# An embedding-interaction kernel: chunk sizes of 18, 32 and 14 samples, and one load of x per chunk

### What does this kernel compute?

```python
# ids: [512, 39]; tables: 39 of [rows, 16]; W0: [39*39, 128]; W1: [39*64, 128]; all float32
e = stack([tbl_f[ids[:, f]] for f in range(39)], axis=1)          # [512, 39, 16]
z0 = einsum('bid,bjd->bdij', e, e).reshape(512, 16, 39 * 39)
cur0 = relu(einsum('bdk,kl->bld', z0, W0))                        # [512, 128, 16]
next_h, direct0 = split(cur0, 2, axis=1)
z1 = einsum('bid,bjd->bdij', e, next_h).reshape(512, 16, 39 * 64)
cur1 = relu(einsum('bdk,kl->bld', z1, W1))
z = sum(concat([direct0, cur1], axis=1), axis=-1)                 # [512, 192]
h = concat([z, dense_ctx], axis=1)                                # [512, 208]
h = relu(h @ W_top1 + b_top1); h = relu(h @ W_top2 + b_top2)
y = h @ W_top3                                                    # [512, 1]
```

### What was edited?

The chunks have 18 samples, then fifteen times 32, then 14: 17 chunks. Every chunk's instructions are as wide as the chunk. Chunk 0 takes 6 gathers in place of 11, the last chunk 5. The first `zeros` matmuls are 11 in place of 18. `pick(1)` and layer 0 of chunk 1 stand after the fifth unit of layer 1 of chunk 0, `pick(2)` and layer 0 of chunk 2 ahead of layer 1 of chunk 1, and `pick(3)` ahead of layer 1 of chunk 2. From chunk 4 on each chunk has its own table in DRAM and its own five index loads, into one of four slots of `x`; five gathers of the chunk after it stand between the last gather of a chunk and its loads. The dense layers run for 498 samples early and for 14 at the end. The diff, cut to its core; the other lines put `WIDTHS[c]`, `GATHERS[c]`, `SIZES[c]` and `FIRST[c]` in the place of the constants, skip the two stores of the left-over samples for the last chunk, and lay out the ids to fit:

```diff
-SB = NC // D
-CH = B // SB
-
+
+SIZES = [18] + [32] * 15 + [14]
+CH = len(SIZES)
+FIRST = [sum(SIZES[:c]) for c in range(CH)]
+WIDTHS = [D * size for size in SIZES]
...
-GATHERS = 10
 PICKED = 4
-PICK_GATHERS = 11
-IDS = PICKED * PICK_GATHERS + (CH - PICKED) * GATHERS
+GATHERS = [6, 11, 11, 11] + [10] * 12 + [5]
+IDS = sum(GATHERS)
+IDS_AT = [sum(GATHERS[:c]) for c in range(CH)]
 TAIL_P = PARTS * F
 TAIL_F = 4
-TAIL_ROWS = GATHERS
+TAIL_ROWS = 10
...
-L0_AT = 3
-AHEAD = 4
+L0_AT = [5, 0] + [3] * (CH - 3)
+AHEAD = 5
 ES = 3
-WARM_UP = 18
+WARM_UP = 11
 RING = 4
-XS = 2
-PC = 2 * NC
+XS = 4
 H1, H2 = 512, 256
 M1, M2 = H1 // P, H2 // P
 DENSE = 16
-LATE = B - SB
+LATE = FIRST[CH - 1]
...
-        e = sb("e", [P, ES, PICK_GATHERS * D])
-        x_pair = [None, None] + [nc.dram_tensor(f"x_pair{m}", [FR, PC], F32, kind="Internal").ap()
-                           for m in range(2, CH // 2)]
-        x = sb("x", [P, XS, POS, PC])
+        e = sb("e", [P, ES, max(GATHERS) * D])
+        x_rows = [nc.dram_tensor(f"x_rows{c}", [FR, WIDTHS[c]], F32, kind="Internal").ap()
+                  if c >= PICKED else None for c in range(CH)]
+        x = sb("x", [P, XS, POS, NC])
...
         def unit0(c, k):
-            return k if c == 0 else U0 + (c - 1) * (U0 + U1) + L0_AT + k
+            return k if c == 0 else U0 + (c - 1) * (U0 + U1) + L0_AT[c - 1] + k
 
         def unit1(c, k):
-            return U0 + c * (U0 + U1) + k + (U0 if k >= L0_AT and c + 1 < CH else 0)
+            return U0 + c * (U0 + U1) + k + (U0 if c + 1 < CH and k >= L0_AT[c] else 0)
 
         def x_at(c):
-            m, first = c // 2, c % 2 * NC
-            return x[:, m % XS, :, first:first + NC]
-
-        def ids_at(c):
-            return c * PICK_GATHERS if c < PICKED else PICKED + c * GATHERS
-
+            return x[:, c % XS, :, 0:WIDTHS[c]]
+
+        def has_tail(c):
...
+            return PARTS * GATHERS[c] < SIZES[c]
...
-            def load_pair(m):
-                for c in (2 * m, 2 * m + 1):
-                    pool.wait_ge(x_stored[c % ES], stored_of(c))
-                pool.wait_ge(prod_ready, unit1(2 * (m - XS) + 1, U1 - 1) + 1)
+            def load_x(c):
+                pool.wait_ge(x_stored[c % ES], stored_of(c))
+                if c >= XS:
+                    pool.wait_ge(prod_ready, unit1(c - XS, U1 - 1) + 1)
                 for a in range(POS):
                     pool.indirect_dma_start(
-                        out=x[:, m % XS, a, :], out_offset=None, in_=x_pair[m][0:F, :],
+                        out=x_at(c)[:, a, :], out_offset=None, in_=x_rows[c][0:F, :],
                         in_offset=bass.IndirectOffsetOnAxis(ap=index_sb[:, a:a + 1], axis=0),
-                    ).then_inc(x_in[m % XS][a], 16)
+                    ).then_inc(x_in[c % XS][a], 16)
 
             pool.wait_ge(ids_in, 32)
-            for n, cols in enumerate((slice(0, PICK_GATHERS), slice(PICK_GATHERS, IDS))):
+            for n, cols in enumerate((slice(0, GATHERS[0]), slice(GATHERS[0], IDS))):
                 nc.gpsimd.tensor_tensor(rows_sb[:, cols], ids_sb[:, cols], starts_sb[:, cols],
                                         ALU.add).then_inc(rows_ready, 1)
                 pool.wait_ge(rows_ready, n + 1)
                 if n == 0:
-                    gather(0, 0, PICK_GATHERS)
-            gather(1, 0, PICK_GATHERS)
-            gather(2, 0, PICK_GATHERS)
-            gather(3, 0, PICK_GATHERS)
-            gather(4, 0, GATHERS)
+                    gather(0, 0, GATHERS[0])
+            for c in range(1, PICKED + 1):
+                gather(c, 0, GATHERS[c])
+            gather(PICKED + 1, 0, AHEAD)
             pool.wait_ge(index_in, 16)
-            gather(5, 0, GATHERS)
-            gather(6, 0, AHEAD)
-            for m in range(2, CH // 2):
-                load_pair(m)
-                for c in (2 * m + 2, 2 * m + 3):
-                    if c < CH:
-                        gather(c, AHEAD if c % 2 == 0 else 0, GATHERS)
-                if 2 * m + 4 < CH:
-                    gather(2 * m + 4, 0, AHEAD)
+            for c in range(PICKED, CH):
+                load_x(c)
+                if c + 1 < CH:
+                    gather(c + 1, AHEAD, GATHERS[c + 1])
+                if c + 2 < CH:
+                    gather(c + 2, 0, AHEAD)
...
             for c in range(CH):
-                if 2 <= c + 1 < PICKED:
-                    pick(c + 1)
+                if c == 2:
+                    pick(3)
                 for k in range(U1):
-                    if k == L0_AT and c == 0:
-                        pe.wait_ge(x_ready[1], POS)
-                    if k == L0_AT and c + 1 < CH:
+                    if c + 1 < CH and k == L0_AT[c]:
+                        if c < 2:
+                            pick(c + 1)
+                            pe.wait_ge(x_ready[c + 1], POS)
                         for k0 in range(U0):
                             contract0(c + 1, k0)
                     contract1(c, k)
...
             take_x(0)
             take_h(0)
-            take_x(1)
             for c in range(CH):
                 if c + 1 < CH:
+                    if c + 1 < PICKED:
+                        take_x(c + 1)
                     take_h(c + 1)
-                    if 2 <= c + 2 < PICKED:
-                        take_cur1(c)
-                        take_x(c + 2)
-                        continue
                 else:
                     act.wait_ge(mlp_in, MLP_IN)
...
-                    elif c % 2 == 0:
-                        dve.wait_ge(x_in[c // 2 % XS][a], loaded_of(c // 2))
+                    else:
+                        dve.wait_ge(x_in[c % XS][a], loaded_of(c))
...
-                    if k == L0_AT and c + 1 < CH:
+                    if c + 1 < CH and k == L0_AT[c]:
```

More of the change, by code:

```diff
@@ L171, in unit0, with loaded_of @@
         def unit0(c, k):
-            return k if c == 0 else U0 + (c - 1) * (U0 + U1) + L0_AT + k
+            return k if c == 0 else U0 + (c - 1) * (U0 + U1) + L0_AT[c - 1] + k
         def unit1(c, k):
-            return U0 + c * (U0 + U1) + k + (U0 if k >= L0_AT and c + 1 < CH else 0)
+            return U0 + c * (U0 + U1) + k + (U0 if c + 1 < CH and k >= L0_AT[c] else 0)
         def x_at(c):
-            m, first = c // 2, c % 2 * NC
-            return x[:, m % XS, :, first:first + NC]
-        def ids_at(c):
-            return c * PICK_GATHERS if c < PICKED else PICKED + c * GATHERS
+            return x[:, c % XS, :, 0:WIDTHS[c]]
+        def has_tail(c):
+            return PARTS * GATHERS[c] < SIZES[c]
         def gathered_of(c):
-            return 16 * sum(PICK_GATHERS if n < PICKED else GATHERS for n in range(c % ES, c + 1, ES))
+            return 16 * sum(GATHERS[c % ES:c + 1:ES])
         def stored_of(c):
-            return X_STORED * len([n for n in range(c % ES, c + 1, ES) if n >= PICKED])
-        def loaded_of(m):
-            return 16 * (m // XS)
+            return 16 * sum(PARTS + (2 if has_tail(n) else 0) for n in range(c % ES, c + 1, ES) if n >= PICKED)
+        def loaded_of(c):
+            return 16 * len([n for n in range(c % XS, c + 1, XS) if n >= PICKED])
         def spread_of(c):
             return H_IN * (c // 2 + c % 2)
-        X_STORED = 16 * (PARTS + 2)
         H_IN = 16 * 2
@@ L211, in _ @@
                 sp.wait_ge(gathered[c % ES], gathered_of(c))
-                rows = x_pair[c // 2][:, c % 2 * NC:(c % 2 + 1) * NC]
                 for r in range(PARTS):
[L214 to L218, removed]
+                    first = r * GATHERS[c] * D
+                    width = min(GATHERS[c] * D, WIDTHS[c] - first)
+                    sp.dma_start(x_rows[c][0:F, first:first + width],
+                                 e[r * F:(r + 1) * F, c % ES, 0:width]).then_inc(x_stored[c % ES], 16)
+                for n in range(2 if has_tail(c) else 0):
+                    first = (PARTS * GATHERS[c] + n) * D
                     at = n * TAIL_F * D
                     sp.dma_start(
-                        rows[:, first:first + D].rearrange("(j k) d -> j k d", k=TAIL_F),
+                        x_rows[c][:, first:first + D].rearrange("(j k) d -> j k d", k=TAIL_F),
                         e[TAIL_P:TAIL_END, c % ES, at:at + TAIL_F * D].rearrange("j (k d) -> j k d", d=D),
@@ L236, in gather @@
                 for k in range(first, end):
-                    at_k = ids_at(c) + k
+                    at_k = IDS_AT[c] + k
                     pool.indirect_dma_start(
@@ L283, in contract0 @@
                     t = 2 * k + n
-                    ins = nc.tensor.matmul(acc0[c % 2][:, :], w0_sum[:, t, :],
-                                           prod[:, u % RING, n, :],
+                    ins = nc.tensor.matmul(acc0[c % 2][:, 0:WIDTHS[c]], w0_sum[:, t, :],
+                                           prod[:, u % RING, n, 0:WIDTHS[c]],
                                            start=(t == 0), stop=(t == TILES0 - 1))
@@ L295, in contract1 @@
                     t = 2 * k + n
```

(79 more changed lines are left out.)

### What did one profiled run look like?

One profiled execution on the slowest core, in us unless ns is written; L12 is line 12 of the kernel. 1 busy time (PEld: TensorE's weight loads), 2 busy tenths in 40 slices (PEclk: granted clock), 3 DMA queues, 4 the chain that ended last, 5 costly groups with the idle time before them and its releaser, 6 DMA issues.

```text
span 435.3 us, 3090 instructions
## 1 busy us (share of the span) xinstructions
PE 429.9 (99%) x1100; PEld 201.0 (46%) x1100; DVE 298.5 (69%) x280; ACT 40.9 (9%) x71; POOL 245.7 (56%) x200
## 2 busy tenths in 40 slices
PE   8989999999999999999999999999999999999997
PEld 3556455464444444444444444444444444444444
DVE  1246765758788778787887878787787787778210
ACT  1024012030000000000000000000000000000212
POOL 5787887888888878858885888488622000000000
PEclk9999999999999999999999999999999999999999
DMA  8400140412815381548235631666075505041000
GB/s 244 131 6 7 14 93 8 89 26 60 263 43 104 110 239 14 97 125 203 38 55 144 185 81 19 144 193 109 7 141 203 96 0 92 5 79 19 1 0 0
DMA packets 23841, 37.95 MB, mean 87 GB/s; under 512 B 6645, under 2 KB 11441, under 8 KB 23698
## 3 DMA queue, kind: packets, MB, share of 16 engines
q10 hardware_dynamic: 10320, 17.72, 20.1%
q0 software_dynamic: 9568, 17.08, 14.8%
q1 hardware_dynamic: 3938, 2.95, 2.4%
HBM read 21.05 MB, written 0.96 MB: 51 GB/s over the span
## 4 chain that ended last, share of the span: by engine, by line
PE 91%; POOL 5%; issue 2%; DMA 1%; ACT 0%; DVE 0%
PE acc L296 63%; PE acc L284 21%; POOL e L238 5%; PE h_ps L342 3%; PE acc L317 2%; PE h_ps L307 2%; DMA starts_sb<-table_starts 1%; DMA e<-table,rows_sb 1%; PE acc L326 0%; PE acc L342 0%; POOL rows_sb L255 0%; DVE zin_b L520 0%; ACT cur L434 0%; ACT h_sb L445 0%; ACT y_sb L448 0%
## 5 line engine op out<-in xcount | busy, mean ns | idle before, releaser
L296 PE MATMUL acc<-prod,w_sb 128*128 128x512 f32 x640 | 278.2, 592 | 0.0
L507 DVE TENSOR_TENSOR prod<-x,h 128x1024 f32<-128x1024 f32 x160 | 194.4, 1224 | 61.0 <-PE acc L296 28.9
L238 POOL DMA_INDIRECT e<-table,rows_sb x164 | 207.1, 1263 | 49.9 <-issue 48.8
L296 PEld LDWEIGHTS acc<-prod,w_sb 128*128 128x128 f32 x640 | 121.4, 190 | 151.9 <-issue 151.9
L284 PE MATMUL acc<-prod,w_sum 128*128 128x512 f32 x224 | 98.8, 592 | 0.4 <-DVE prod L488 0.4
L488 DVE TENSOR_TENSOR prod<-x 128x1024 f32<-128x1024 f32 x48 | 58.6, 1226 | 38.6 <-PE acc L296 18.8
L284 PEld LDWEIGHTS acc<-prod,w_sum 128*128 128x128 f32 x224 | 42.5, 190 | 53.7 <-issue 53.7
L248 POOL DMA_INDIRECT x<-x_pair,index_sb x30 | 37.6, 1252 | 30.5 <-DVE prod L507 14.4
L434 ACT ACTIVATE cur<-acc 128x512 f32<-128x512 f32 x16 | 9.6, 597 | 172.6 <-PE acc L296 172.6
L415 ACT ACTIVATE h_direct<-acc 128x512 f32<-128x512 f32 x16 | 9.6, 597 | 164.5 <-PE acc L284 164.5
L520 DVE TENSOR_REDUCE zin_b<-cur 128x32 f32<-128x512 f32 x16 | 10.9, 680 | 14.6 <-ACT cur L434 14.6
(11 more groups left out here) (26 smaller groups left out, 43.1 us busy)
## 6 DMA issues: line engine op xcount, KB each, us to landing
h<-h_direct ACTq DMA_DIRECT2D x60, 256.0 KB, 5.9
e<-table,rows_sb POOLq DMA_INDIRECT x164, 3.3
w_sb<-w SPq DMA_DIRECT2D x1, 1280.0 KB, 11.7
x_pair<-e SPq DMA_DIRECT2D x36, 24.4 KB
wt_sb<-wt ACTq DMA_DIRECT2D x1, 512.0 KB, 10.2
x<-x_pair,index_sb POOLq DMA_INDIRECT x30, 5.9
w_ij<-w0a ACTq DMA_DIRECT2D x1, 448.0 KB, 4.0
w_ji<-w0b ACTq DMA_DIRECT2D x1, 448.0 KB, 7.4
```

Of the source, the lines that this page charges most:

```text
L238: pool.indirect_dma_start(out=e[:, c % ES, k * D:(k + 1) * D], out_offset=None, in_=table, in_offset=bass.IndirectOffsetOnAxis(ap=rows_sb[ ...
L296: ins = nc.tensor.matmul(acc1[c % 2][:, :], w1_sb[:, t, :], prod[:, u % RING, n, :], start=(t == 0), stop=(t == TILES1 - 1))
L507: nc.vector.tensor_tensor(prod[:, u % RING, :, :], x_at(c)[:, a, :].unsqueeze(1).broadcast_to([P, 2, NC]), h[:, c % 2, 2 * q:2 * q + 2, :] ...
```

### What were the times without the change?

| what | before |
|---|---|
| median time | 437.0 us |
| time of the profiled execution | 437.16 us |
| its span | 435.3 us |
| TensorE matmul busy | 429.9 us (99%) |
| VectorE busy | 298.5 us (69%) |
| GpSimd busy | 245.7 us (56%) |
| ScalarE busy | 40.9 us (9%) |
| share of the 16 DMA engines, 5 to 10 and 10 to 15 us | 1.01 and 0.98 |
| first matmul of `pick(0)` starts | 20.07 us |
| last index load of x starts | 328.1 us |

### What was expected?

TensorE was taken to bound the kernel, so only the start could shorten much. The sum -5 - 2 + 2 + 1 - 0.8, about -5 us, gave 432 us, between 427 and 439, most likely within 2% (0.73).

### Did it help?

The edit saved 0.68% of the run time.

| what | before | after |
|---|---|---|
| median time | 437.0 us | 433.92 us |
| span of the profiled execution | 435.3 us | 432.1 us |
| TensorE matmul busy | 429.9 us (99%) | 423.7 us (98%) |
| VectorE busy | 298.5 us | 299.7 us |
| GpSimd busy | 245.7 us (56%) | 295.9 us (68%) |

The ratio of the times is 0.9932, with a 95% interval of 0.9917 to 0.9947: faster by 3.1 us, and within 2%. One of the five executions of the kernel before took 1631.86 us, far from all others of it (24 in all); it does not move the median.

The account below looks back on a forecast made before the run.

Parts of the forecast that it names:

- What bounds the kernel: Whole kernel: TensorE never stops from 35.8 us to the last contraction at 428.7 us, 23.2 us a chunk.
- The start: Before `pick(0)`: five fewer gathers are 6.2 us, counted as 5, so `pick(0)` at 15 in place of 20.07 us.
- about 2 us less for the narrower chunk 0: Chunk 0: its smaller width takes about 2 us less in pick and spreading of h.
- new waits for the copies of x: Ahead of layer 0 of chunks 1 and 2: about 2 us of new waits.
- stalls among the short units at the end: End of the kernel: 0.5 to 1 us of stalls among short units.
- a shorter tail: After the last contraction: the tail of 6.6 us shrinks by 0.8 us.
- GpSimd's pace: GpSimd's loads of x: 15 instructions at about 1.6 us, 24 us a chunk against TensorE's 23.2.
- 1 us of stall near the end: Near the end: 1 us of stall, counted for GpSimd's loads of x falling behind TensorE.
- a lead of 12 us and a loss of 0.7 us a chunk: GpSimd's first load of x: at about 83 us, some 12 us ahead of need, losing 0.7 us a chunk.
- the way to the other side: Chunks 14 to 15: store waits of 1.3 us a chunk make x 10 us late, about 441 us, not faster.
- the price of a store wait: GpSimd's index loads: every wait for a store, as the 4.08 us before the load at 189.28, comes on top.

### Why was the prediction right?

Forecast were 432 us and a range of 427 to 439, by a start some 5 us earlier with small costs on both sides of it; measured were 433.9 us.

**What bounds the kernel: right.** TensorE sets the end. From chunk 4 on its work repeats every 23.2 us before and after, with no wait.

**The main cause of the outcome: the first useful matmul starts earlier, since six gathers stand before it and not eleven.** In the profiles it starts at 16.21 in place of 20.07 us. With eleven gathers before it again, and the warm-up as long as before, the rest of the change kept, it started at 19.54 us and the kernel took 435.96 us: 2.0 of the 3.1 us were gone. Those 2.0 us are 3.3 us of earlier start less 1.3 us that a half clock took back. With the finer loads of x alone, in the kernel before, it took 437.01 us, as long as before: they gave nothing.

**The start was oversized: 5 us, for 3.9 in the profiles and 3.3 by the gathers.** The prediction took 20.07 us for the landing of the eleven gathers. They had landed by 19.5 us, and the first pick began when the warm-up ended. The loads of weights also held the gathers up longer than estimated. The last gather of chunk 0 took 5.94 us to land while the DMA engines were 0.96 busy from 10 to 15 us. With the 1280 KB of layer 1's weights held back until it had landed, it took 3.8 us, and the first pick, `pick(0)`, started at 14.07 us. The Trainium skill states in "DMA: Bandwidth & Descriptors", section "Queues, rings and completion order", that each engine round-robins between the queues it has work for, packet by packet; the trace agrees in that a small gather landed later, 5.94 us for 3.8, among more large loads.

**Missed: the clock.** The prediction counted about 2 us less for the narrower chunk 0. The spreading of h did shrink by 1.5 us (3.67 to 2.18 us). The pick and the wait behind it did not, 5.0 us against 4.9, where at the full clock they took 3.7. The shorter warm-up ended 2.5 us before `pick(0)` could start, and the granted clock was 0.50 (1.2 GHz) from 17 to 20 us. Three more warm-up matmuls kept it at 1.00 and brought layer 0 forward by 1.40 us and the time to 432.6 us. The Trainium skill, "TensorE: Matmul & The Clock Gate", section "Part 1: The HAM clock gate", says that "the default state is throttled, and activity releases the throttle"; the trace agrees in that the first warm-up records took 0.85 us and later ones 0.43, and in that the granted clock was 0.50 after a gap of 2.5 us and 1.00 again from 20.4 us on, with the matmuls running. It did not fall after every gap: in one execution of the kernel with 14 warm-up matmuls it stayed at 1.00 after one of 2.2 us.

**The small terms about cancelled.** The prediction had new waits for the copies of x, stalls among the short units at the end, and a shorter tail. The new waits were 1.4 us, for 2 expected. The tail shrank by 0.6 us (6.6 to 6.0), for 0.8. The chain shows no stall at the end, for 0.5 to 1 us expected. In its place the dense layers' early part grew from 14.6 to 15.1 us, as it works on 498 samples and not 480. A matmul of 288 columns took 9.94 / 20 = 0.50 us, 3% more per column than one of 512, which is 0.3 us over layer 1 of chunk 0. Layer 0 behind each of the two new waits took 6.28 us in the chain in place of 6.01, which is 0.5 us. Together: -3.9 + 0.1 - 1.5 + 1.4 - 0.6 + 0.5 + 0.3 + 0.5 = -3.2 us, as much as the span fell.

**GpSimd's pace: right in kind, off in both sizes, and left out of the sum.** GpSimd, which issues 15 indirect DMAs a chunk, was to fall behind TensorE slowly. The prediction counted 1 us of stall near the end, which its sum of -5 does not hold; with it the forecast would have been 433. It took a lead of 12 us and a loss of 0.7 us a chunk. The distance from the first load of a chunk to its layer 0 was 29.1 us at chunk 4, of which some 10.6 are needed, so a lead of 18 us, and the loss was 1.5 us a chunk, 16 us over eleven. Some 2.3 us were left, and nothing was paid. A lead too small and a loss too small partly cancelled, which is luck. One execution of the kernel with three more warm-up matmuls, where a store came 3.7 us late, had TensorE wait 2.2 us for x at chunk 15. That is the way to the other side that the prediction named (x 10 us late near the end), at a fifth of its size. For the price of a store wait the prediction took 4.08 us before an index load at 189.28 us of the kernel before, but that row gives "issue" as the reason and names no store. A later one does, at about the same price:

```profile
233.84 1.27 POOL L248 DMA_INDIRECT x<-x_pair,index_sb  x1 [4.13 <-DMA x_pair<-e]
```

**Why not more: the next bound is close behind.** With the start of layer 0 brought forward by 3.5 us, through the later load of layer 1's weights, the kernel took 435.1 us, 1.2 us longer. The gathers of chunk 2 came 2.3 us too late, and behind that wait the clock was 0.50 for most of the next pick, 1.8 us more. The room behind the new start is more than the 1.4 us that the longer warm-up used, and less than 3.5.

**What stays open:** about 1.0 us of the gain remains with eleven gathers first (1.1 us between the spans). By the profiles it is 0.5 us of a shorter warm-up, 1.2 of fewer pick columns at the full clock, 1.5 of shorter spreading of h and 0.6 of the tail, less 1.4 for the new waits, 0.5 behind them, 0.5 in the dense layers and 0.3 for the narrow columns. No run took these apart.

### What carries over to other kernels?

When a kernel is full on one engine from its first real work to its end, only the start and the tail are to be had, and a smaller first chunk buys the start. The warm-up has to be fitted anew to the new start: where it ended 2.5 us short of the first real matmul, the pick that it should speed up ran at half the clock, and where it ended 1.1 us short it did not. Before buying more of the start, read how late the next two inputs land, since a wait that the earlier work uncovers costs its own length and can cost the clock behind it.

### What did the runs show of the hardware that was not expected?

- A gap of 2.5 us in TensorE's work after 12.3 us of matmuls was followed by a granted clock of 0.50 for about 3 us, and a wait of 2.3 us at 46 us by the same; the gaps of 0.7 us in front of layer 0 were not. A gap of 1.1 us in front of `pick(0)` left it at 1.00 too, and so did, in one execution, a wait of 2.2 us at 364 us.
- The first warm-up matmuls ran at half the later pace, one record each 0.85 us in place of 0.43, up to 7.6 us in the kernel before and up to 5.0 us in the kernel with eleven gathers first. The granted clock read 1.00 in all these stretches. So the column doesn't show this slow start, and the same 36 records took from 17.49 to 18.78 us.
- An indirect DMA kept GpSimd busy for 0.94 us where VectorE was idle (360 to 364 us with x late), and for up to 1.99 us where VectorE multiplied. With 0.30 us between them, 15 of them should take 18.6 us and took 24.6, the waits for stores included. The Trainium skill, "GPSIMD Engine Reference", section "Specifications", lists GpSimd's access to SBUF as shared with VectorE's two-input instructions, which fits these rows; no run here took VectorE away.
- A gather landed 3.1 us after its issue in the median, and 5.9 to 6.1 us after it in two places where large loads or broadcasts had the DMA engines up to 0.9 busy or more.
